# Output phases: unit K+2's norm within the output projection, its transposes around the halves of the dt/B/C product, sums signalled by block, and scans of units 1 and 3 from zero

### What does this kernel compute?

```python
h = h + _L1_attn_ref(_layernorm(h))
h = h + _L1_ffn_ref(_layernorm(h))

# _L1_attn_ref, H=1024, D=2048, N=16, R=64
u, gate = split(hidden @ W_in.T)
u = silu(causal_conv4(u) + conv_b)
dt, Bm, Cm = split(u @ Wx.T, [R, R + N])       # each then RMS-normalised
delta = softplus(dt @ Wdt.T + dt_bias)
def step(state, xs):
    d_t, B_t, C_t, u_t = xs
    dA = exp(d_t[..., None] * A)
    state = dA * state + (d_t * u_t)[..., None] * B_t[:, None, :]
    return state, einsum('bdn,bn->bd', state, C_t)
y = (scan(step, zeros) + u * D_param) * silu(gate)
return y @ W_out.T

# _L1_ffn_ref
return x @ (ternary * scales_by_group).T
```

### What does the change do?

In the phases of units 0 and 1, the four blocks of unit K+2's residual are loaded at steps 4 to 7 of the output projection into four slots (before: two, refilled), their statistics are taken at steps 9 and 10, and they are normalised at steps 13 and 14. The transposes of two of them stand between the halves of the dt/B/C product, those of the other two behind it. The last step of the output projection and of the feed-forward product signals each of its four blocks by itself, and the additions into `H` take them in that order. The normalised `H` has four slots in `ring`, and the first feed-forward weights are made between its blocks. In units 1 and 3 the scans start from zero: ScalarE makes the first token's decay for 16 states in one instruction, GpSimd multiplies it by the kept state once per tile, and adds the result to the first column of each `dBu` group.

```diff
 HB, DL, YB, UB, GB = 0, 4, 5, 6, 7
 SX = 6
 OUT_ORDER = (2, 3, 0, 1)
+H_ORDER = (3, 0, 1, 2)
+N_PAIR = (0, 1, 2, 0)
+X_PAIR = (1, 2, 0, 3)
+PO, PF = 16 + 3, 8 + 3
...
+        first = sb("l1_first", [P, 2, NS])
+        past = sb("l1_past", [P, 2, NS])
...
         Hn = s3[:, :, :].rearrange("p (t h) n -> p t (h n)", h=2)
+        Hu = [Hn[:, 0, :], Hn[:, 1, :], sg_new[:, :, :].rearrange("p s n -> p (s n)"),
+              sg_old[:, :, :].rearrange("p s n -> p (s n)")]
...
-            def norm_loads(K, before, tiles_=range(4)):
-
-
-                for t in tiles_:
-                    if t >= 2:
-                        sp.wait_ge(s_xt, 2 * (before + t - 1))
-                    sp.dma_start(Hn[:, t % 2, :], rows(h_dram, K, t)).then_inc(s_hn[t % 2], 16)
...
@@ -1168,6 +1172,11 @@
                     sp.dma_start(wr[:, j % 4, :], a["w_out"][j, :, :]).then_inc(s_fin[j % 2], 16)
                     if j == 1 and more:
                         keep_gate(K + 1, DT - 1, 1)
+                    if j == 4 and more:
+                        for n in range(2):
+                            sp.wait_ge(s_sgs[n], 16 * (K + 2) * (DT // 2))
+                    if 4 <= j < 8 and more:
+                        sp.dma_start(Hu[j - 4], rows(h_dram, K + 2, j - 4)).then_inc(s_hn[j % 2], 16)
                     if j % 4 == 1:
                         t = j // 4
                         sp.dma_start(H[:, t, :], rows(h_dram, K, t)).then_inc(s_hl, 16)
...
-                if K + 2 < UNITS:
-                    norm_loads(K + 2, norms_before(K), range(2))
-                if K + 2 < UNITS:
-                    norm_loads(K + 2, norms_before(K), range(2, 4))
...
                         nc.gpsimd.tensor_tensor(dBu[:, q % 2, :, :], du[:, par, :].unsqueeze(1).to_broadcast([P, 4, BANK]),
-                                                rep[:, 4 * q:4 * q + 4, :], ALU.mult).then_inc(s_dBu, 1)
+                                                rep[:, 4 * q:4 * q + 4, :], ALU.mult)\
+                            .then_inc(s_prod if K % 2 else s_dBu, 1)
+                        if K % 2:
+                            if q == 0:
+                                pool.wait_ge(s_dA, m * NS + 2)
+                                apart(pool, s_apart)
+                                nc.gpsimd.tensor_tensor(past[:, par, :], first[:, par, :], tile(state, j), ALU.mult)\
+                                    .then_inc(s_past, 1)
+                                pool.wait_ge(s_past, odd + 1)
+                            pool.wait_ge(s_prod, odd * 4 + (q + 1))
+                            heads = dBu[:, q % 2, :, 0:1].rearrange("p n a -> p (n a)")
+                            nc.gpsimd.tensor_tensor(heads, heads, past[:, par, 4 * q:4 * q + 4], ALU.add)\
+                                .then_inc(s_dBu, 1)
...
-            def dt_b_c(K):
+            def dt_b_c(K, first=0, last=DT):
 
                 w = w_x if K else w_x0
-                pe.wait_ge(s_wx, K * 16 + 16)
-                pe.wait_ge(s_u, K * DT + DT + 1)
-                product(ps[0:SSM, SX, :], [(w[:, j, :], u[:, j, :]) for j in range(DT)]).then_inc(s_ssm, 1)
+                if first == 0:
+                    pe.wait_ge(s_wx, K * 16 + 16)
+                    pe.wait_ge(s_u, K * DT + DT + 1)
+                for j in range(first, last):
+                    ins = nc.tensor.matmul(ps[0:SSM, SX, :], w[:, j, :], u[:, j, :], start=(j == 0), stop=(j == DT - 1))
+                if last == DT:
+                    ins.then_inc(s_ssm, 1)
...
                 for n in range(2 * NS):
+                    if n == 1 and K and K < LAST:
+                        pe.wait_ge(s_h4, (K - 1) * 4 + 2)
                     if n == 3:
...
-                def split_products(parts, w, first, last, free=None):
-
-                    for t in range(4):
+                def split_products(parts, w, first, last, done, order, free=None):
+
+                    for t in order if last else range(4):
                         if free:
                             free(t)
                         xh_, xl_ = parts(t)
@@ -1459,7 +1485,10 @@
                             for h in range(2):
                                 ins = nc.tensor.matmul(ps[:, 2 * t + h, :], l, w[r][:, BANK * h:BANK * h + BANK],
                                                        start=(first and n == 0), stop=(last and n == 2))
-                    return ins
+                        if last:
+                            ins.then_inc(done, 1)
+                    if not last:
+                        ins.then_inc(done, 1)
...
                     split_products(lambda t: (yh[:, j % 2, P * t:P * t + P], yl[:, j % 2, P * t:P * t + P]),
-                                   (wh[:, j % 2, :], wl[:, j % 2, :]), j == 0, j == DT - 1,
-                                   scan_banks_free if j == 0 else None).then_inc(s_po, 1)
+                                   (wh[:, j % 2, :], wl[:, j % 2, :]), j == 0, j == DT - 1, s_po, H_ORDER,
+                                   scan_banks_free if j == 0 else None)
+                x0 = norms_before(K)
                 if more:
                     pe.wait_ge(s_h3, I * 4 + 1)
-                    dt_b_c(K + 1)
-                pe.wait_ge(s_h3, I * 4 + 4)
-                x0 = norms_before(K)
-                if K + 2 < UNITS:
-                    for t in range(4):
-                        if t == 2:
-                            mean_squares(K + 1)
-                        if t == 3:
-                            pe.wait_ge(s_raw, K + 2)
-                            pe.wait_ge(s_rr, K + 2)
-                        transposes(t, Hn, x0 + t + 1)
-                    pe.wait_ge(s_xT, 2 * x0 + 8)
-                    pe.wait_ge(s_Tl, 8 * (K + 2))
+                    dt_b_c(K + 1, 0, DT // 2)
+                    for t in range(2):
+                        pe.wait_ge(s_h3, I * 4 + t + 2)
+                        transposes(N_PAIR[t], Hu[t], x0 + t + 1)
+                    dt_b_c(K + 1, DT // 2, DT)
+                    pe.wait_ge(s_h3, I * 4 + 4)
+                    transposes(N_PAIR[2], Hu[2], x0 + 3)
+                    mean_squares(K + 1)
+                    pe.wait_ge(s_Tl, 8 * (K + 1) + 2)
+                    transposes(N_PAIR[3], Hu[3], x0 + 4)
                     x0 += 4
-                elif more:
-                    mean_squares(K + 1)
-                    pe.wait_ge(s_raw, K + 2)
-                    pe.wait_ge(s_rr, K + 2)
-                for t in range(4):
-                    transposes(t, ring, x0 + t + 1)
+                for n, t in enumerate(H_ORDER):
+                    if more and n < 3:
+                        pe.wait_ge(s_Tl, 8 * (K + 1) + 2 * n + 4)
+                    elif more:
+                        pe.wait_ge(s_raw, K + 2)
+                        pe.wait_ge(s_rr, K + 2)
+                    transposes(X_PAIR[n] if more else t, ring[:, n, :], x0 + n + 1)
                 pe.wait_ge(s_xl, 8 * (I + 2))
                 for k in range(KT):
                     pe.wait_ge(s_fl, I * KT + k + 1)
...
 
-            def inverse_rms(K):
+            def squares(K):
                 act.wait_ge(s_ssm, K + 1)
                 nc.scalar.activation(sqr[:], ps[0:SSM, SX, :], ACT.Square).then_inc(s_sqr, 1)
+
+            def inverse_rms(K):
                 act.wait_ge(s_ms, K + 1)
                 step.link(nc.scalar.activation(rr[:], ps[0:SSM, SX + 1, :], ACT.Ln, scale=rlen[:], bias=eps6[0:SSM, :]))
...
+
+                def first_decay(j, par):
+
+                    nc.scalar.activation(first[:, par, :], tile(cols, j)[:, A_0:A_0 + NS], ACT.Exp,
+                                         scale=delta[:, par, 0:1])
 
...
                         nc.scalar.activation(ps[:, HB + n % 4, :], delta[:, par, :], ACT.Exp, scale=column(j, A_0 + n))\
                             .then_inc(s_dA, 1)
+                        if n == 0 and K % 2:
+                            first_decay(j, par)
...
+                def high_ffn(k, I=I):
+
+                    act.wait_ge(s_wf, I * KT + k + 1)
+                    if k >= 2:
+                        act.wait_ge(s_pf, I * PF + k - 1)
+                    nc.scalar.activation(wh[:, k % 2, :], ring[:, k % 2, :], ACT.Copy).then_inc(s_fh, 1)
 
...
 
                 nc.scalar.preload_act_table_set(LN_EXP)
                 if K == LATE:
+                    squares(K + 1)
                     inverse_rms(K + 1)
                     continue
+                v0 = norms_before(K)
                 for j in range(2, DT):
                     high(j)
-                v0 = norms_before(K)
-                x0 = 2 * v0
-                if K + 2 < UNITS:
+                    if j == 12 and more:
+                        for t in range(4):
+                            inverse_std(t, v0 + t + 1)
+                        v0 += 4
+                x0 = 2 * norms_before(K)
+                for n, t in enumerate(H_ORDER):
+                    inverse_std(4 + t, v0 + norms_late(K) + n + 1)
```

(179 more changed lines are left out.)

21 lines of the change are left out of this document (9 added, 12 removed).

### What does the profiler show before the change?

How to read it: one execution, slowest core, us unless ns; L and a number is a source line. 1 busy time by engine, 2 the same in 40 slices (tenths; PEclk the granted TensorE clock), 3 DMA queues, 4 the chain that set the end, 5 groups by cost and what they waited for, 6 DMA issues and landing times.

```text
span 3444.8 us, 32419 instructions
## 1 busy us (share of the span) xinstructions
PE 3022.2 (88%) x9564; PEld 1771.6 (51%) x9564; DVE 2514.8 (73%) x2615; ACT 1618.5 (47%) x2907; POOL 1888.8 (55%) x818
## 2 busy tenths in 40 slices
PE   2699999899899999987999989789999888788797
PEld 1344444586455556664555557645555433333275
DVE  2546554343999995459999954599999499999835
ACT  1331422244677774235666642267777354444331
POOL 6133220000899993008999930089999288888600
PEclk9799999999899999988999999889999998899898
DMA  8323411496023323441222234212222334344252
GB/s 222 71 61 68 92 37 43 166 326 229 35 104 106 107 108 128 146 150 53 102 101 97 100 125 153 103 52 104 102 102 102 112 110 135 111 149 157 77 186 70
DMA packets 139946, 396.31 MB, mean 115 GB/s; under 512 B 15750, under 2 KB 31680, under 8 KB 127424
## 3 DMA queue, kind: packets, MB, share of 16 engines
q1 hardware_dynamic: 130624, 361.45, 30.2%
q0 software_dynamic: 9216, 33.56, 5.0%
HBM read 306.87 MB, written 88.08 MB: 115 GB/s over the span
## 4 chain that ended last, share of the span: by engine, by line
PE 35%; DVE 29%; issue 10%; ACT 5%; POOL 1%; DMA 1%; DVEq 1%; ACTq 0%; SPq 0%; POOLq 0%
DVE l_ps L1959 21%; PE l_ps L1284 12%; PE l_ps L1460 11%; DVE l_g L1973 6%; PE l_ps L1430 5%; PE l_ps L1384 3%; PE l_ps L1298 2%; ACT l_ps L1704 1%; ACT L1709 1%; ACT L1581 1%; DMA l_w_out_rows<-in_w_out 1%; PE l_ps L1278 1%; PE l_ps L1434 1%; POOL l_dBu L1253 0%; ACT shared L1691 0%
## 5 line engine op out<-in xcount | busy, mean ns | idle before, releaser
L1253 POOL TENSOR_TENSOR l_dBu<-l_s,l_rep 128x2048 f32<-128x2048 f32 x256 | 1168.1, 4563 | 57.1 <-DVE l_ps L1959 55.5
L1430 PE MATMUL l_ps<-l_g,l_ident 128*128 128x512 f32 x1536 | 783.3, 635 | 188.3 <-DVE l_g L1973 187.8
L1704 ACT ACTIVATE l_ps<-l_s,l_cols 128x512 f32<-128x512 f32 x1024 | 682.6, 684 | 421.5 <-DVE l_g L1973 390.5
L1973 DVE TENSOR_TENSOR l_g<-l_ps,l_rep 128x1024 f32<-128x1024 f32 x512 | 627.0, 1225 | 37.2 <-DVE l_ps L1959 1.8
L1959 DVE TENSOR_TENSOR_SCAN l_ps<-l_ps,l_state,l_dBu 128x512 f32<-128x512 f32 x512 | 630.1, 1275 | 7.7 <-ACT l_ps L1704 7.6
L1959 DVE TENSOR_TENSOR_SCAN l_ps<-l_ps,l_dBu 128x512 f32<-128x512 f32 x512 | 598.2, 1214 | 0.2
L1298 PE MATMUL l_ps<-l_Th,l_w_in_parts 128*128 128x512 f32 x1536 | 592.0, 443 | 0.1
L1430 PEld LDWEIGHTS l_ps<-l_g,l_ident 128*128 128x128 f32 x1536 | 297.2, 200 | 532.1 <-issue 280.8
L1245 POOL TENSOR_TENSOR l_s<-l_s,shared 128x512 f32<-128x512 f32 x64 | 81.7, 1277 | 682.6 <-DVE l_rep L1931 682.6
L1238 POOL TENSOR_TENSOR l_g<-l_g 128x512 f32<-128x512 f32 x256 | 325.7, 1272 | 59.2 <-DVE l_g L1973 49.7
L1298 PEld LDWEIGHTS l_ps<-l_Th,l_w_in_parts 128*128 128x128 f32 x1536 | 288.7, 188 | 133.6 <-issue 78.8
(11 more groups left out here) (235 smaller groups left out, 4208.7 us busy)
## 6 DMA issues: line engine op xcount, KB each, us to landing
l_w_in_parts<-w_in_split SPq DMA_DIRECT2D x96, 1024.0 KB, 5.1
l_ring<-in_w_out SPq DMA_DIRECT2D x128, 256.0 KB, 3.1
l_w_out_rows<-in_w_out SPq DMA_DIRECT2D x48, 512.0 KB, 3.9
l_ring<-in_w_in SPq DMA_DIRECT2D x32, 512.0 KB, 4.9
w_in_split<-l_wh SPq DMA_DIRECT2D x32, 512.0 KB, 5.7
w_in_split<-l_wl SPq DMA_DIRECT2D x32, 512.0 KB, 6.7
gates<-l_sg_new SPq DMA_DIRECT2D x64, 256.0 KB, 2.0
l_sg_old<-gates SPq DMA_DIRECT2D x64, 256.0 KB, 2.8
```

What stands on the lines that cost most here:

```text
L1253: nc.gpsimd.tensor_tensor(dBu[:, q % 2, :, :], du[:, par, :].unsqueeze(1).to_broadcast([P, 4, BANK]), rep[:, 4 * q:4 * q + 4, :], ALU.mult ...
L1430: ins = nc.tensor.matmul(ps[:, YB, :], ident[:], g[:, p % 4, n, :], start=(at_ == 0 and n == 0), stop=False)
L1704: nc.scalar.activation(ps[:, HB + n % 4, :], delta[:, par, :], ACT.Exp, scale=column(j, A_0 + n))\
L1973: tt_(g[:, p % 4, :, :], h2, rep[:, NS + 2 * p:NS + 2 * p + 2, :], ALU.mult).then_inc(s_g, 1)
```

### How long did it take before?

| | |
|---|---|
| median of 3 runs | 3450.83 us |
| profiled execution | 3446.63 us, span 3444.8 us, mean granted TensorE clock 0.951 |
| busy share of the span | PE 88%, DVE 73%, POOL 55%, ACT 47% |
| chain that ended last | PE 35%, DVE 29%, issue 10%, ACT 5% |
| unit 1's scans, 1555 to 2045 us | of 490.00 us: DVE 462.83 busy, PE 443.97, POOL 422.70 |
| a stretch of unit 0's output phase, 1380 to 1500 us | of 120.00 us: PE 102.22 busy, DVE 62.09, ACT 33.76, POOL 0.00 |

### What happened to the run time?

Change in run time: -1.9%.

The changed kernel took 3386.59 us, the median of 4 runs (3383.23 to 3387.59). On the same chip the kernel before took 3451.66 us; the ratio is 0.9814, with a 95% interval of 0.9802 to 0.9826, so about 64 us or 1.9% faster. That is inside the stated range of 3386 to 3430, only 0.6 us above its lower end, and 21 us under the predicted 3408.

The account below looks back on a forecast made before the run. TensorE's waits on other engines were taken to bound the output phases, VectorE and then GpSimd the scans of units 1 and 3. Phases 30 + 7 + 8 = 45 us saved, scans zero; predicted 3408 us, between 3386 and 3430.

Parts of the forecast that it names:

- 45 us on the phases: Output phases of units 0, 1 and 3: 30 us from two earlier feed-forward products, 7 us hidden additions, about 8 us last phase.
- 15 us for each of two gaps: Units 0 and 1, behind the output projections: feed-forward product about 15 us sooner, the norm moved and dt/B/C started after one block.
- 7 us for two tails: Ends of both phases of units 0 and 1: signals by block hide about three of four additions, 3.5 us each.
- 8 us for the last phase: Last phase, no norm to move: additions hidden at both sums and first weights made earlier, about 8 us.
- 28 us of TensorE's work: What stays in the gap: 13.99 us of dt/B/C product, 64 transposes and one small product, some 28 us at the old pace.
- the next unit's norm moves into the projection: Units 0 and 1: VectorE has idle time in the projection for the norm, during which TensorE mostly waited in the gap.
- the hidden additions: Additions into H, 4.62 us: signals by block hide about three of four, 3.5 us at both phases' ends.
- the count of zero for the scans: Scans of units 1 and 3: zero counted, between 16 us won and 15 us lost, with GpSimd becoming the limit.
- five small operations: Added on GpSimd per tile, units 1 and 3: about 0.35 to 0.4 us each with waits, 1.8 to 2 us in all.
- The stated way to a slower kernel: Small operations cost 0.7 us each, a tile 30.7 us, scans lose 51 us: 3457 us; chance of slower 0.03.

### Why was the prediction nearly right, and what it mis-sized?

**The main cause.** About 44 of the 64 us come from the three output phases (the output projection, the feed-forward product and what stands between and behind them, in units 0, 1 and 3), and 13 to 17 from the zero start of the scans in units 1 and 3. With the scans put back on the kept state alone, the kernel took 3399.19 us, and the ratio to the kernel before rose from 0.9814 to 0.9863. Within the phases most of the gain, 31.4 us, lies in the gap between the two products, which fell from 44.7 to 29.0 us in units 0 and 1. The gap of unit 0 before and after (the stretch, its length, busy time of TensorE, of its weight loads, VectorE, ScalarE and GpSimd, the granted clock, the share of DMA, GB/s):

```profile
1439.12:1483.83 44.71, 26.93 (x98) 16.16 (x99) 35.65 (x57) 15.39 (x36) 0.00 (x0) 0.80 0.11 36
1437.57:1466.57 29.00, 21.88 (x100) 12.67 (x98) 24.02 (x39) 13.93 (x29) 0.00 (x0) 0.98 0.13 42
```

TensorE's idle time in it fell from 17.8 to 7.1 us, and the time for nearly the same instructions from 26.9 to 21.9, at the higher clock. Two undoings brought 11.6 of the 15.7 us back: the norm of unit K+2 behind the additions again, 3.5 us, and on top of it dt/B/C's normalisation in its old place in VectorE's list, 8.1 us. Signalling the four blocks of each product together at its end cost 15.8 us over the three phases, mostly behind the products.

**The phases: the sum held, in part by luck.** The prediction put 45 us on the phases: 15 us for each of two gaps between output projection and feed-forward product, 7 us for two tails (from the end of the feed-forward product to the next first scan) and 8 us for the last phase. Measured: 15.7 us for each gap, 9.5 us for the two tails, and 8.8 us in the last phase's gap and end, 49.7 us together. Longer products and a later start gave 5.5 back, and the three stretches together are 44.2 us shorter, so that the totals agree better than their parts. (Taken off 3450.83, the 45 us make 3406; the stated 3408 has 2 us more that no term gives.) The gap's length, too, came out for another reason than the one given: the prediction left 28 us of TensorE's work in it, at the pace of before and without waits, and measured were 21.9 us of work at a faster pace and 7.1 us of waits, 6.22 of them just ahead of the feed-forward product.

**The phases: the reason was only partly the right one.** The prediction said that TensorE mostly waits in the gap, and that the gap shrinks because the next unit's norm moves into the projection. TensorE was busy for 26.9 of the 44.7 us. With the norm alone put back behind the additions, 3.5 of the 15.7 us returned (gap 32.5 us, 3389.78 us in all). The larger part, as far as it was undone, hung on the order in which VectorE took its work: it normalised dt/B/C ahead of the second half of the unit's norm, and so stood waiting for the dt/B/C product, its mean square and a root, with ready work behind in its list. When this order was put back on top, the gap grew from 32.5 to 40.6 us and the time to 3407.2 us; VectorE was idle for 5.03 and 2.02 us ahead of two operations of 0.75 and 0.69 us, and TensorE waited 5.84 us for the third block. Timeline of the kernel before, the same places:

```profile
1456.17 0.75 DVE L1831 TENSOR_SCALAR l_raw<-l_ps,l_ln_w 112x512 f32<-112x512 f32 x1 [1.08 <-ACT l_squares L1629]
1458.88 0.69 DVE L1834 TENSOR_TENSOR l_ssm<-l_raw,l_rr 112x512 f32<-112x512 f32 x1 [1.96 <-ACT l_rr L1632]
...
1462.48 1.97 PE L1278 MATMUL l_ps<-l_ident,l_s 128*128 128x128 f32 x8 [5.17 <-DVE l_s L1826]
```

VectorE itself waited less there, 3.04 us, but TensorE's wait for the third block was nearly the same. The two causes are not independent: the 8.1 us were measured with the norm behind the additions, and the old order with the norm in the projection was not run, so that how the 11.6 us split between the two is not shown. The signals by block are worth 1.6 us of this gap, and cutting the dt/B/C product into halves 0.6, each undone alone. Of the 44.7 us, 4.1 remain above the 40.6; the signals lie in them, and the rest (four slots, earlier feed-forward weights) was not tried by itself.

**The tails.** The prediction counted the hidden additions, 3.5 us per phase. Units 0 and 1 won 4.9 and 4.5 us, though the zero start takes 1.6 us of unit 0's back, as the first scan of unit 1 waits that long for GpSimd. The surplus is in line with TensorE's clock: the kernel before waited 2.45 us for additions there, and the products behind it ran at a granted clock of 0.58 and 0.72 over 12 us, after the change at 1.00 and 0.90. With all four blocks signalled at the end, the two tails came out at 26.7 and 22.2 us, with the clock at 0.77 in the first and 1.00 in the second.

**The scans: the right mechanism, a wrong size.** The step that failed is the count of zero for the scans. The prediction said that VectorE's scans get shorter by 0.98 us a tile (128 channels, 16 scans), and that GpSimd then becomes the limit and uses the gain up, because each of five small operations (the product of first decay and kept state, and four additions) costs 0.35 to 0.4 us with its wait, 1.8 to 2 us a tile. The first part holds: a scan takes 1214 ns now, and in unit 1 VectorE waits for GpSimd where it did not before. Timeline of VectorE in the changed kernel, at a tile's first scan:

```profile
1704.17 1.22 DVE L2008 TENSOR_TENSOR l_g<-l_ps,l_rep 128x1024 f32<-128x1024 f32 x1
1705.93 2.35 DVE L1994 TENSOR_TENSOR_SCAN l_ps<-l_ps,l_dBu 128x512 f32<-128x512 f32 x2 [0.53 <-POOL l_dBu L1273]
```

But the five operations cost less. Timeline of GpSimd in the changed kernel, one product with and one without the multiplication by the state:

```profile
1671.93 4.56 POOL L1261 TENSOR_TENSOR l_dBu<-l_s,l_rep 128x2048 f32<-128x2048 f32 x1
1676.45 0.22 POOL L1268 TENSOR_TENSOR l_past<-l_first,l_state 128x16 f32<-128x16 f32 x1
1676.84 0.20 POOL L1273 TENSOR_TENSOR l_dBu<-l_dBu,l_past 128x4 f32<-128x4 f32 x1 [0.17 <-POOL l_past L1268]
1677.01 1.27 POOL L1245 TENSOR_TENSOR l_g<-l_g 128x512 f32<-128x512 f32 x1
1678.23 4.53 POOL L1261 TENSOR_TENSOR l_dBu<-l_s,l_rep 128x2048 f32<-128x2048 f32 x1
1682.85 0.20 POOL L1273 TENSOR_TENSOR l_dBu<-l_dBu,l_past 128x4 f32<-128x4 f32 x1
1683.00 1.31 POOL L1245 TENSOR_TENSOR l_g<-l_g 128x512 f32<-128x512 f32 x1
```

From start to start, the product takes 4.77 us with its small addition (1678.23 to 1683.00) and 5.08 us where the state's multiplication comes too (1671.93 to 1677.01). Before, a product was followed by the next operation after about 4.53 us, so an addition adds 0.24 us and the pair 0.55. Over the four groups of a tile that is some 1.3 us (1.4 by the medians of the unit), not 1.8 to 2. The idle time that GpSimd had behind the slower scans, about 2 us of a tile, covered it: in unit 1, GpSimd's waits for VectorE's scans fell from 20.2 to 0.2 us. A steady tile takes 28.7 us now, where it took 29.07 and where VectorE alone needs 28.10 by the even units. With one more small operation behind each addition, such tiles took 29.06 us and the kernel 3394.37 us (ratio 0.9845 against 0.9814): GpSimd does set the pace of them, as predicted, and the zero start keeps what GpSimd leaves of it, 10.8 us in unit 1, where the even units' 452.0 us would have allowed 15.2.

In unit 3 VectorE's scans also wait 12.3 us for ScalarE's decays, and ScalarE 42.3 us for TensorE; 6.6 us are won, of which 2.3 go back because the output projection starts later behind the scans. So the 13 to 17 us that the prediction left out are most of its miss of 21 us.

**Slower.** The stated way to a slower kernel needed 0.7 us for each small operation; at 0.24 to 0.31 us it was far off.

### What carries over to other kernels?

When an engine takes its work in order, look in the timeline for a short operation with a long wait ahead of it and ready work behind it: putting that one operation back in its old place cost 8.1 us here, putting the whole norm back into the gap 3.5. A wait with little ready behind it is another matter: in the changed kernel VectorE still waits 4.03 us ahead of the same operation, and the gap is 29.0 us all the same. Size small operations by the distance between the starts of their neighbours and not by their rows' durations, and set idle time that the change itself makes available against them. When a wait on TensorE's path is removed, look at the granted clock behind it too: 5.0 of the 15.7 us that a gap lost were nearly the same instructions at a higher clock.

### What was unexpected of the hardware?

**A scan's initial value.** A scan of 512 elements took 1275 ns on average when it started from a column of a tile, and 1214 ns from the constant 0; with the kept state alone put back into the changed kernel it was 1274 ns again.

**TensorE's clock behind a short wait.** In the 12 us from the end of the feed-forward product on, the kernel before ran at a granted clock of 0.58 and 0.72. The columns are the stretch, its length, the busy time of TensorE, of its weight loads, VectorE, ScalarE and GpSimd, the granted clock, the share of DMA and GB/s.

```profile
1529.00:1541.00 12.00, 9.60 (x19) 6.09 (x20) 6.66 (x8) 2.71 (x5) 0.00 (x0) 0.58 0.83 312
2224.00:2236.00 12.00, 9.55 (x24) 5.79 (x24) 7.39 (x9) 3.31 (x6) 0.00 (x0) 0.72 0.79 298
```

The same stretches of the changed kernel, from the same view:

```profile
1513.00:1525.00 12.00, 10.31 (x39) 6.29 (x38) 7.17 (x10) 7.16 (x13) 0.00 (x1) 1.00 0.87 336
2176.00:2188.00 12.00, 10.31 (x36) 6.70 (x35) 6.81 (x10) 6.84 (x12) 0.00 (x0) 0.90 0.92 345
```

Timeline of TensorE in the kernel before, at the start of the first of these stretches:

```profile
1528.34 0.61 PE L1460 MATMUL l_ps<-l_wh,l_xl 128*128 128x512 f32 x2
1531.40 0.79 PE L1284 MATMUL l_ps<-l_ssm_high,l_identr 112*128 112x512 f32 x1 [2.45 <-DVE l_H L2044]
1531.99 0.63 PE L1284 MATMUL l_ps<-l_ssm_low,l_identr 112*128 112x512 f32 x1
```

Products of this shape took 0.63 us here and 0.39 to 0.40 us at the same place of the changed kernel, which has no wait there: the lower and the higher of the clock's two levels, 1.2 and 2.4 GHz. Ahead of the fall TensorE had been busy all through the feed-forward product and idle for 2.45 us. The Trainium skill ("TensorE: Matmul & The Clock Gate", Part 1) says that the throttled clock is the default state and that activity releases it; the trace agrees in unit 0, with 0.58 behind the wait and 1.00 without it. In unit 1 of the changed kernel, at 0.90, the products were slow for some 3 us behind a later wait of 1.69 us. With the sums signalled at their end, TensorE waited 1.3 and 0.4 us at the first place in both units, and the clock fell behind it in unit 0 and not in unit 1, so that a wait of this length does not decide it alone:

```profile
1515.30:1530.00 14.70, 11.30 (x29) 6.38 (x29) 7.98 (x9) 5.66 (x10) 0.00 (x0) 0.77 0.79 303
2185.00:2200.00 15.00, 11.63 (x41) 6.65 (x41) 10.56 (x13) 7.24 (x13) 0.07 (x1) 1.00 0.79 301
```

**A small GpSimd operation.** An operation of 128x4 elements showed a row of 0.20 us and held the engine for 0.15 us when nothing had to be waited for, and 0.24 us with a wait on the product ahead of it. For the big product, the Trainium skill ("GPSIMD Engine Reference", section 3.1) gives 4497 ns for a tensor-tensor add of 2048 float32 elements; the multiplication here took 4564 ns, so the trace agrees closely.
